# Fillers, an earlier pair of maxima and own values in pieces, at the start of the first attention group

### What is the reference?

```python
# x: (4, 1024, 128); 16 heads of 8; 8 experts with 512 hidden units
x = x + 0.5 * ffn(layernorm(x))
x = x + attention(layernorm(x))
x = x + 0.5 * ffn(layernorm(x))

def attention(x):
    q, k, v = (heads(x @ W + b) for W, b in ((Wq, bq), (Wk, bk), (Wv, bv)))
    q, k = apply_rope(q, rope), apply_rope(k, rope)
    attn = softmax(einsum("bhqd,bhkd->bhqk", q, k) / sqrt(8))
    return merge(einsum("bhqk,bhkd->bhqd", attn, v)) @ Wo + bo

def ffn(x):   # every expert computed for every token, the two best weighted
    return sum(combine_w[..., e:e+1] * (gelu(x @ W1[e] + b1[e]) @ W2[e] + b2[e]) for e in range(8))
```

### What was edited?

Fillers are put at two places of the first expert layer's tail, ahead of the first maxima of the next groups, and ahead of the first scores; the fillers between the opening units are redistributed. The pair `("max", 0, 2)` is moved ahead of `turn_xn`, and `("max", 0, 4)` behind the rotation on VectorE. The four own value tiles, which stood together behind `("max", 0, 1)`, are issued as two behind `("max", 0, 2)`, one behind `("max", 0, 3)` and one behind `project`.

```diff
-BUSY = {("turn_xn",): 3, ("max", 0, 3): 2, ("max", 0, 4): 3, ("max", 0, 5): 3, ("place", 0): 4}
-BUSY |= {("max", 1, n): 1 if n < 5 else 2 for n in range(8)}
+BUSY_TAIL = 7, 4
+BUSY = {("turn_xn",): 6, ("turn_max",): 1}
+BUSY |= {("max", 1, n): 1 if n < 4 else 2 for n in range(8)}
+BUSY_EARLY, BUSY_SCORES = 4, 4
...
             second_product(LAST)
+            if first:
+                keep_busy(pe, h_ps[:, HC - 1, :], kept.w_hi[:, 0, 0:P], kept.w_hi[:, 0, 0:CH], BUSY_TAIL[0])
             turn_result(NCH - 1)
+            if first:
+                keep_busy(pe, h_ps[:, HC - 1, :], kept.w_hi[:, 0, 0:P], kept.w_hi[:, 0, 0:CH], BUSY_TAIL[1])
...
-        start = [("max", 0, 1), ("turn_xn",), ("max", 0, 2), ("max", 0, 3), ("project",), ("max", 0, 4), ("max", 0, 5)]
+        start = [("max", 0, 1), ("max", 0, 2), ("turn_xn",), ("max", 0, 3), ("project",), ("max", 0, 4), ("max", 0, 5)]
         start += [("place", 0), ("max", 0, 6), ("place", 1), ("max", 0, 7)]
+
+        own_values = {("max", 0, 2): (0, 1), ("max", 0, 3): (2,), ("project",): (3,)}
...
             start_maximum(0, 3)
-            start_maximum(0, 4)
             u = ("project",)
             rotate(dve, kept, KEY, 1, start_banks(u)[:, 0, :], start_banks(u)[:, 1, :],
                    [(pro_filled, start_place(u))] * 2, [(start_drained(u), start_count(u) - 1), (start_drained(u), start_count(u))])
-            for n in range(5, PAIRS_OF_MAX):
+            for n in range(4, PAIRS_OF_MAX):
                 start_maximum(0, n)
...
                 make(u)
-                if u == ("max", 0, 1):
-                    for n in range(QT):
-                        value_tile(n)
+                for n in own_values.get(u, ()):
+                    value_tile(n)
                 if u[0:2] == ("max", 1) and u[2] < QT:
                     value_tile(QT + u[2])
 
+            turn = start[-1]
+            wait(pe, start_drained(turn), start_count(turn) - 1)
+            busy(start_banks(turn)[:, 0, :], BUSY_EARLY)
             for n, use in enumerate(early):
 
                 u = ("max", 1, PAIRS_OF_MAX - 2 + n // 2)
                 pe.wait_ge(start_drained(u), start_count(u))
                 take(use)
-            make(start[-1])
+            make(turn)
+            pe.wait_ge(start_drained(("values",)), start_count(("values",)))
+            busy(s_bank(0), BUSY_SCORES)
```

### What does the profiler show before the change?

One profiled execution on the slowest core, in us unless ns is written; L12 is line 12 of the kernel. 1 busy time (PEld: TensorE's weight loads), 2 busy tenths in 40 slices (PEclk: granted clock), 3 DMA queues, 4 the chain that ended last, 5 costly groups with the idle time before them and its releaser, 6 DMA issues. The chain is left out here.

```text
span 312.2 us, 3941 instructions; the slowest of 8 cores (307.9 to 312.2 us)
## 1 busy us (share of the span) xinstructions
PE 290.1 (93%) x1330; PEld 197.4 (63%) x1330; DVE 230.3 (74%) x422; ACT 195.1 (62%) x289; POOL 32.4 (10%) x37
## 2 busy tenths in 40 slices
PE   8849999999999987898799999999989999999993
PEld 3537888888888856565554545545434477788871
DVE  3579889967879997589789988889712174467784
ACT  1498578687686621631466675676679707988660
POOL 3210070000100003464000001001001010000000
PEclk9997999999999996999699999999999999999998
DMA  5927806122111111012110011000000000311001
GB/s 127 269 89 126 307 1 143 38 67 67 34 45 25 52 32 27 1 23 38 26 43 0 6 24 32 15 2 0 1 2 0 2 1 0 112 63 64 34 1 34
DMA packets 14229, 15.41 MB, mean 49 GB/s; under 512 B 2082, under 2 KB 8906, under 8 KB 14082
## 3 DMA queue, kind: packets, MB, share of 16 engines
q1 hardware_dynamic: 14210, 15.18, 18.7%
HBM read 12.70 MB, written 0.31 MB: 42 GB/s over the span
## 5 line engine op out<-in xcount | busy, mean ns | idle before, releaser
L608 DVE TENSOR_TENSOR ffn_h_lo<-ffn_h,ffn_h_hi 128x1024 fp32r<-128x1024 f32 x48 | 58.7, 1224 | 25.9 <-ACT ffn_h_hi L751 25.7
L745 ACT ACTIVATE ffn_h<-ffn_h_ps,kept_b_col 128x512 f32<-128x512 f32 x96 | 61.1, 684 | 25.2 <-PE ffn_h_ps L99 25.1
L1335 ACT ACTIVATE kept_region<-attn_all_ps 128x512 f32<-128x512 f32 x96 | 50.9, 603 | 34.1 <-PE attn_all_ps L1448 33.6
L99 PE MATMUL ffn_h_ps<-kept_turned,kept_w_hi 128*128 128x512 f32 x192 | 65.8, 403 | 2.5 <-ACT ffn_h L745 2.5
L1189 DVE TENSOR_REDUCE kept_neg_max_part<-attn_all_ps 128x1 f32<-128x512 f32 x96 | 60.3, 682 | 9.5 <-PE attn_all_ps L1410 9.4
L751 ACT ACTIVATE ffn_h_hi<-ffn_h 128x1024 fp32r<-128x1024 f32 x48 | 50.5, 1057 | 1.0 <-PE ffn_y_ps L99 1.0
L99 PEld LDWEIGHTS ffn_h_ps<-kept_turned,kept_w_hi 128*128 128x128 f32 x192 | 36.9, 192 | 12.3 <-issue 2.5
L99 PE MATMUL ffn_y_ps<-ffn_h_hi,kept_w_hi 128*128 128x512 f32 x96 | 38.5, 401 | 0.1
L99 PE MATMUL ffn_h_ps<-kept_turned,kept_w_lo 128*128 128x512 f32 x96 | 38.4, 400 | 0.0
L99 PE MATMUL ffn_y_ps<-ffn_h_lo,kept_w_hi 128*128 128x512 f32 x96 | 37.7, 392 | 0.0
L99 PE MATMUL ffn_y_ps<-ffn_h_hi,kept_w_lo 128*128 128x512 f32 x96 | 37.5, 391 | 0.0
(11 more groups left out here) (163 smaller groups left out, 341.2 us busy)
## 6 DMA issues: line engine op xcount, KB each, us to landing
ffn_c_wide<-combine_weights SPq DMA_DIRECT2D x24, 256.0 KB, 3.6
kept_region<-in_W SPq DMA_DIRECT2D x16, 256.0 KB, 6.4
kept_rope<-in_rope SPq DMA_DIRECT2D x1, 1024.0 KB, 8.0
kept_x_all<-in_x SPq DMA_DIRECT2D x2, 256.0 KB, 5.6
kept_turned<-kept_high_k SPq DMA_DIRECT2D x24, 16.0 KB
kept_region<-in_W SPq DMA_DIRECT2D x1, 320.0 KB, 5.5
kept_first_query<-kept_high_q SPq DMA_DIRECT2D x4, 64.0 KB, 2.1
attn_query<-kept_high_q SPq DMA_DIRECT2D x4, 64.0 KB, 2.5
```

The source lines that it names most:

```text
L99: ins = pe.matmul(out, lhs[a], rhs[b], start=start and n == 0, stop=stop and n == len(pairs) - 1)
L608: dve.tensor_tensor(h_lo[:, i % 2, c], h[:, i % H_RING, c], h_hi[:, i % 2, c].bitcast(F32), ALU.subtract).then_inc(lo_ready, 1)
L745: act.activation(h[:, i % H_RING, c, :], h_ps[:, c, :], ACT.Gelu_apprx_tanh, bias=kept.b_col[:, e * HC + c:e * HC + c + 1]).then_inc(gelu_ ...
L1335: act.activation(prob[:, k % 2, pair * PAIR + n, :], s_bank(g * EXPS + PAIR * p + n), ACT.Exp, scale=SCALE).then_inc(exp_done, 1)
```

### What were the times without the change?

| | |
|---|---|
| median of 3 runs (range) | 312.7 us (312.3 to 326.1) |
| profiled execution | 313.97 us, span of the slowest core 312.2 us |
| spans of cores 0 to 7 | 311.3, 307.9, 309.4, 312.2, 310.1, 308.9, 309.0, 311.0 us |
| mean granted TensorE clock of cores 0 to 7 | 0.970, 0.984, 0.979, 0.970, 0.974, 0.985, 0.980, 0.970 |
| TensorE matmuls busy | 290.1 us (93%) |
| VectorE busy | 230.3 us (74%) |
| ScalarE busy | 195.1 us (62%) |

### What did the forecast say?

Between the expert layers the kernel was taken as bound by VectorE's chain of maxima and, behind it, TensorE at its granted clock. Gains 3.2 + 2.8 = 6.0, less about 0.9, made 5.1 us: 307.6 us, range 305.0 to 311.0.

### Did it help?

The changed kernel takes 308.85 us (308.3 to 309.6, four runs). Against runs of before from the later comparisons (312.56 us median) it is 3.7 us. Executions in which cores of one die ran at a lower clock and the time was longer, such as those of 326.1 and 328.1 us of the kernel before, are left out of every comparison.

The account below looks back on a forecast made before the run.

Parts of the forecast that it names:

- Opening: Start of attention phase: fillers cover idle gaps, transposes start about 1 us earlier, rotation near 127 not 131.6 us; gain 3.2 us.
- own values cut up and two pairs of maxima issued first: Opening: with these, VectorE reduces one pair behind the normalisation and transposes start about 1 us earlier; part of 3.2 us.
- Second dip: Start of scores, slow cores only: half clock for about 5.7 us; half of that, 2.8 us, returns if fillers keep the clock.
- The cue: Start of scores: 1.25 us of TensorE idleness, after which the clock was said to be at half.
- Both gains: Opening and start of scores on the slowest core: 3.2 + 2.8 = 6.0 us, before the deduction of about 0.9.
- the 5.1 forecast: Whole kernel: net gain of 5.1 us, from 6.0 less about 0.9, giving 307.6 us.
- the 0.9 us set aside for delays: Deduction from the sum: about 0.9 us for fillers delaying the phase change or a score, and cores where a dip stays.
- If the clock falls anyway: Opening and scores: six fillers cost about 0.5 us each, rotation gains nothing, dip in scores every run; 314 us.
- The chances: Kernel time: faster by over 2% 0.33, within 2% 0.63, slower by over 2% 0.04.

### Why the forecast of the gain was right in direction and too large

The main cause of the measured gain is that VectorE's chain of maxima in the first attention group ends sooner, because the fillers keep TensorE, which feeds it, at full clock, and because one reduction no longer stands in front of the rotation. Full clock also shortens the first scores on the cores that had a dip there. Of the 3.9 us that a core gains in the mean, the fillers alone bring 2.4 us, and with them in place the one move brings 1.2 us more. (The new order with the old fillers brings 2.2 us, so part of the gain can be had either way: the two add up to 3.9 and not to 4.6.) From the transposes that end the expert layer to the first probabilities-times-values product a core needs 34.25 us instead of 37.4 to 39.2 (38.2 in the mean); after that every kernel takes the same 95 us of attention. With the new fillers alone, in the old order, that stretch was 35.8 us and the kernel took 310.4 us (ratio 0.9931); with one reduction moved behind the rotation as well, 34.6 us and 309.3 us (0.9892); TensorE's new order, the own values in pieces and the redistributed fillers together bring the last 0.4 us of the stretch; the time is then 308.85 us (0.9885), which the intervals don't tell from 309.3.

Point by point, the prediction was 307.6 us, in a range of 305.0 to 311.0 which holds the result:

- *Opening: half clock is avoided, the rotation starts near 127 instead of 131.6 us with one more reduction behind it, a gain of 3.2 us.* This held: the rotation started at 127.1 us on the same core (127.8 on the slowest), the stretch behind the rotation grew by 1.15 us, and expert layer's end to first score fell from 33.3 us to 30.3. That is 3.0 us. The turned tokens' transposes began 5.7 instead of 6.5 us after the layer's last ones, 0.9 us earlier where 1 us was said.
- *The gain comes from own values cut up and two pairs of maxima issued first.* This attribution failed. With TensorE's order and the values left as they were, and only the fillers and the one move on VectorE made, all but 0.4 us of the stretch's 3.9 us was there, and with the fillers alone the transposes began just as early. What VectorE waited 1.44 us for was a pair that stood behind the projection and three fillers in TensorE's queue, while VectorE held it in front of the rotation; putting it behind the rotation takes 1.2 us off the stretch. The move doesn't shorten any instruction. It takes a wait out of the chain and lets TensorE work during the rotation, where it had idled for 1.47 us.
- *Second dip: after 1.25 us of idleness the clock is at half for 5.7 us, in a stretch where TensorE is busy throughout, so half of that, 2.8 us, comes back, and the slowest core gains it.* This is the step that failed: the term measured 1.9 us, not 2.8. From first score to first product a core with a dip needs 5.85 us, one without 3.95. TensorE was busy almost throughout at half clock, where the 14 matmuls of this stretch start about 0.43 us apart; at full clock they start 0.23 us apart and fill 3.2 of the 3.95 us, and the other 0.7 us is waiting that the slower clock had hidden. What was busy at half clock was taken to be busy at full clock too. The cue was misread as well: the clock was already at half when the idle time of 1.25 us began, so it had fallen while the maxima were turned.
- *Both gains add up on the slowest core, and so on the kernel.* The first half held and the second failed. In the profiled execution cores 0, 3 and 7 had the second dip, and on core 3, the slowest, the two places together came back at 4.9 us (39.2 to 34.3), close to the 5.1 forecast; the 0.9 us set aside for delays, of which hardly any came, made up for the 0.9 us by which the dip was over-sized, and that is luck. But the slowest core's span fell by 3.9 us only, from 310.8 to 306.9 us in the mean of the runs, about as the mean of all cores did (4.0). Core 3 was no longer the slowest in the profiled execution: core 1 was, which had reached the stretch 0.6 us later than core 3 did. In 12 of 19 later runs of the kernel before, the slowest core's mean clock was 0.970 or lower, as on the cores of the profile with both dips (0.970; the others 0.974 to 0.985); that those cores had the second dip is likely, and no trace shows it. With the fillers ahead of maxima and scores taken out of the changed kernel, four of eight cores had the dip at 1.0 to 1.8 us each, and the kernel took 1.0 us more.
- *Fillers cost about 0.9 us in delay or in dips that stay.* Those of the tail delay the phase change by 0.2 us: on a core that kept full clock without the tail's fillers, the rotation came after 8.9 instead of 9.1 us. Those ahead of the early maxima and the scores cost nothing up to the first score, 30.3 us after the expert layer's end with and without them. No dip stayed between 60 and 280 us in the profiled execution.
- *If the clock falls anyway, 314 us.* It didn't. Where the fillers of the tail were left out, it fell on seven cores, and on one of them the six fillers ahead of the turned tokens held those up by 2 us, as feared; yet the kernel took 310.1 us, because the new order stood and the dip at the scores stayed away.

The sum by what was measured is 3.0 us of opening, 1.9 us more on the cores with the second dip, 3.9 us in the mean over the cores of the profile, and 3.6 us on the kernel's time. The chances, too, leaned on "within 2%", which is where it came out, though with a gain well beyond the noise.

Of the price of a clock dip: the Trainium skill, "TensorE: Matmul & The Clock Gate", section Terms, puts it at about the time spent throttled times one minus the share of pulses passed. For the part of the second dip that lies behind the first score on core 3, some 5.4 us at 0.50, that would be 2.7 us, an estimate. The traces give less, 1.9 us, since in this stretch TensorE would have waited for 0.7 us at full clock; here the measurement decides.

### What carries over to other kernels?

When an engine waits twice for another, ask of the second wait what the waiting engine could do instead: here the projection it needed next was ready, and moving one reduction behind it was worth more (1.2 us) than reordering TensorE's queue, cutting up the values and moving fillers together (0.4 us). Fillers and order have to be looked at together: fillers cost when the clock has fallen, and an order that leaves TensorE idle for 3 us brings a dip of its own, as putting that one reduction back in front did (312.0 us). A stretch that is busy throughout at half clock need not be so at full clock: count its matmuls at the full-clock distance before halving it. A gain that only some cores have counts for the kernel only until another core is the slowest; compare distances within a core before adding them up.

### What did the runs show of the hardware?

- Whether and when the clock falls around the same gaps differs between cores. In the kernel before TensorE idled for 2.25 us, worked for 0.7 to 1.1 us on the transposes and idled for 1.05 us more, on every core; all eight fell to half clock, one inside the first gap, five inside the second, two within 0.7 us behind it. With the new order and no fillers in the tail, with the same two gaps, seven fell and one didn't, in one execution. At the maxima and first scores, after idle times of 1.1 and 0.4 us, three of eight fell in the kernel before while the maxima were turned; with the fillers there taken out of the changed kernel three fell at that place and a fourth 1.3 us of idleness later, at the first score. Where TensorE idled for 3.06 us in one piece (the one move undone), all eight fell, some inside the gap and some up to 1.3 us behind it.
- Fillers 128x512 start 0.23 us apart at full clock (seven in 1.77 us). At half clock six took 2.87 us, and score matmuls of the same shape started 0.43 us apart (154.33, 154.76 and 155.18 us in the kernel before). The Trainium skill, "TensorE: Matmul & The Clock Gate", section Part 1, gives 215.7 and 426.7 ns for back-to-back ones; at half clock the trace agrees, at full clock it shows a little more.
- In the profiled execution of the changed kernel all eight cores were granted full clock, 1.00, from 60 to 280 us, with matmuls busy for 213.6 of the 220 us. The Trainium skill, "TensorE: Matmul & The Clock Gate", section Part 1, states that a peak-current limit takes a die to 13/16 of the clock once three of its cores run dense matmuls; this execution doesn't show it, and for it the measurement decides.
